# One-hot table lookups of the first macro reordered, with every second table's low part subtracted from a PSUM copy

### Which function is being tuned?

```python
e = jnp.stack([tbl_0[ids[:, 0]], ..., tbl_26[ids[:, 26]]], axis=1)   # 2048 x 27 x 128
dot = jnp.einsum('bnd,bmd->bnm', e, e)
z = flat[:, idx]                      # pairs i < j
h = jnp.concatenate([z, dense_ctx], axis=1)
h = jnp.maximum(h @ W_top1 + b_top1, 0.0)
h = jnp.maximum(h @ W_top2 + b_top2, 0.0)
y = h @ W_top3
```

### What was edited?

The first lookup group is done by a function of its own: all of its first table, as soon as that table's rest is made, and then all of its second. The spreads of ids, the turns of tile 0 and the lookups of the first macro alternate in a new order, and ScalarE and VectorE follow it: a rest is made ahead of the one-hot rows of its group, and ScalarE shifts ids 2 before it rounds table 3. For every second table ScalarE copies the rounded part into PSUM as well (the two banks of the network, idle then), and VectorE subtracts that copy. The ids as floats move to the space of the last table's high part, and a small matrix selects the row to spread. In all later macros the sixth lookup goes ahead of the first tile's turns, on TensorE and in ScalarE's copies; in macros without a sixth lookup ScalarE's order changes too, as the shift of ids 1 of the next macro comes ahead of the copies of turned rows.

```diff
@@ -94,7 +94,6 @@
     assert all(tables[f].shape[0] == ROWS_P * c for f, c in zip(one_hot, CHUNKS)) and N2 == 2
 
 
-    EARLY = 4
     looks = [(m, g) for m in range(MACROS) for g in range(NGR) if g < NGR - 1 or m not in GATHER_ALL]
     look_no = {x: i for i, x in enumerate(looks)}
     first_unit, units = {}, 0
@@ -113,12 +112,15 @@
         rows_due.append(counts[i % RING])
 
 
-    bank_uses = [("look", 0, g) for g in range(EARLY)]
+    bank_uses = [("look", 0, 0), ("look", 0, 1)]
+    for g in range(TG):
+        bank_uses += [("turn", 0, g)] + [("look", 0, g + 2)]
     for m in range(MACROS):
-        bank_uses += [("look", m, 4)] * (m > 0)
+        bank_uses += [("look", m, g) for g in (4, 5) if m > 0 and (m, g) in look_no]
         for h in range(2):
-            bank_uses += [("turn", 2 * m + h, g) for g in range(len(row_groups(2 * m + h)))]
-            after = [(m, 4)] * (m == 0) + [(m, 5), (m + 1, 0), (m + 1, 1)] if h == 0 else [(m + 1, 2), (m + 1, 3)]
+            if m > 0 or h > 0:
+                bank_uses += [("turn", 2 * m + h, g) for g in range(len(row_groups(2 * m + h)))]
+            after = [(m + 1, 0), (m + 1, 1)] if h == 0 else [(m + 1, 2), (m + 1, 3)]
             bank_uses += [("look", *x) for x in after if x in look_no]
     use_of = {u: i for i, u in enumerate(bank_uses)}
 
@@ -131,6 +133,7 @@
             return ctx.enter_context(nc.semaphore(name))
 
         ident = sb("ident", [P, P])
+        group_of_row = sb("group_of_row", [NGR, NGR], f32r)
         shifts = {w: sb(f"shifts{w}", [P, 2]) for w in WIDTHS}
         table_hi = [sb(f"table_hi{k}", [P, CHUNKS[k], DIM], f32r) for k in range(NO)]
         table_lo = [sb(f"table_lo{k}", [P, CHUNKS[k], DIM], f32r) for k in range(NO)]
@@ -163,11 +166,14 @@
 
 
         first_ids = feats_t[0:NGR, 0:2, :].bitcast(i32).rearrange("p c b -> p (c b)")
-        first_ids_f = feats[:, :, :].rearrange("p h i -> p (h i)")[0:NGR, 0:2 * MACRO]
+        first_ids_f = table_hi[NO - 1][:, :, :].rearrange("p c d -> p (c d)")[0:NGR, 0:2 * MACRO]
 
         look = [ctx.enter_context(nc.psum_tensor(f"look{i}", [P, BANK], f32)) for i in range(BANKS)]
         prod = ctx.enter_context(nc.psum_tensor("prod", [P, 2, BANK], f32))
-        mlp = [ctx.enter_context(nc.psum_tensor(f"mlp{i}", [P, BANK], f32)) for i in range(2)]
+        mlp_banks = ctx.enter_context(nc.psum_tensor("mlp", [P, 2, BANK], f32))
+        mlp = [mlp_banks[:, i, :] for i in range(2)]
+
+        high = mlp_banks[:, :, :].rearrange("p i c -> p (i c)")[0:ROWS_P, :].rearrange("p (c d) -> p c d", d=DIM)
 
 
         last_turned = [look[use_of["turn", TILES - 1, g] % BANKS] for g in range(TG)]
@@ -180,6 +186,7 @@
         weights_in = sem("weights_in")
         table_in = [sem(f"table_in{k}") for k in range(NO)]
         hi_made = sem("hi_made")
+        hi_copied = sem("hi_copied")
         lo_made = sem("lo_made")
         first_index_in = sem("first_index_in")
         index_in = sem("index_in")
@@ -330,7 +337,7 @@
 
                 if g >= 2:
                     pe.wait_ge(ids_shifted, g - 1)
-                nc.tensor.matmul(prod[:, g % 2, :], ident[0:NGR, g:g + 1].broadcast_to([NGR, P]), first_ids_f,
+                nc.tensor.matmul(prod[:, g % 2, :], group_of_row[:, g:g + 1].broadcast_to([NGR, P]), first_ids_f,
                                  start=True, stop=True).then_inc(ids_spread, 1)
 
             def turn_rows(t, first=0, last=None):
@@ -366,6 +373,26 @@
                     last.then_inc(hot_used, 1)
                     if quads and quads[u + 1] > quads[u]:
                         products(t, quads[u], quads[u + 1])
+
+            def look_up_first():
+
+                k, n = GROUPS[0]
+                bank = open_bank(("look", 0, 0))
+                for i in range(n):
+                    pe.wait_ge(lo_made, k + i + 1)
+                    for u in range(UNITS[0]):
+                        pe.wait_ge(hot_made, u + 1)
+                        for part in range(2):
+                            c = part * UNITS[0] + u
+                            at = (part * n + i) * MACRO
+                            seen = hot[u % HOTS][0:ROWS_P, at:at + MACRO]
+                            half = bank[:, i * MACRO:(i + 1) * MACRO]
+                            nc.tensor.matmul(half, table_hi[k + i][0:ROWS_P, c, :], seen,
+                                             start=(c == 0 and i == 0), stop=False, skip_group_check=True)
+                            last = nc.tensor.matmul(half, table_lo[k + i][0:ROWS_P, c, :], seen,
+                                                    start=False, stop=(c == CHUNKS[k] - 1), skip_group_check=True)
+                        if i == n - 1:
+                            last.then_inc(hot_used, 1)
 
             def products(t, lo, hi):
                 if lo == 0:
@@ -492,11 +519,10 @@
                     layer3(m - 2)
                 if m > 0:
                     look_up(m, 4)
-                turn_rows(2 * m)
-                if m == 0:
-                    look_up(m, 4)
                 if (m, 5) in look_no:
                     look_up(m, 5)
+                if m > 0:
+                    turn_rows(2 * m)
                 if 1 < m < LAST:
                     layer3(m - 2)
                 if m < LAST:
@@ -514,12 +540,19 @@
                     look_up(m + 1, 2, 2 * m + 1, FIRST_QUADS)
                     look_up(m + 1, 3, 2 * m + 1, THEN_QUADS)
 
-            pe.wait_ge(first_ids_cast, 1)
+            pe.wait_ge(first_ids_cast, 2)
             spread_ids(0)
             spread_ids(1)
-            for g in range(EARLY):
-                look_up(0, g)
-                spread_ids(g + 2)
+            look_up_first()
+            spread_ids(2)
+            spread_ids(3)
+            look_up(0, 1)
+            for g in range(TG):
+                if g + 4 < NGR:
+                    spread_ids(g + 4)
+                turn_rows(0, g, g + 1)
+                if g + 2 < NGR - 1:
+                    look_up(0, g + 2)
             for m in range(MACROS):
                 macro(m)
             turn_tail(0)
@@ -545,7 +578,14 @@
 
             def round_table(k):
                 act.wait_ge(table_in[k], 32)
+                if k == NO - 1:
+                    act.wait_ge(ids_spread, NGR)
                 nc.scalar.copy(table_hi[k][0:ROWS_P, :, :], coming[k]).then_inc(hi_made, 1)
+                if k % 2 == 1:
+                    act.wait_ge(hi_made, k + 1)
+                    if k > 1:
+                        act.wait_ge(lo_made, k - 1)
+                    nc.scalar.copy(high, table_hi[k][0:ROWS_P, :, :].bitcast(f32)).then_inc(hi_copied, 1)
 
             def copy_turned(t, first=0, last=None):
                 for g in range(first, len(row_groups(t)) if last is None else last):
@@ -624,19 +664,18 @@
 
             def macro(m):
                 if m == 0:
-                    copy_turned(0, 0, 3)
-                    round_table(NO - 1)
-                    copy_turned(0, 3)
                     shift_ids(1, 0)
                     copy_looked_up(0, 4)
+                    copy_turned(0, 3)
                 else:
                     pack_both(m - 1)
                     shift_ids(m + 1, 0)
                     copy_looked_up(m, 4)
-                    copy_turned(2 * m)
                 shift_ids(m + 1, 1)
                 if (m, 5) in look_no:
                     copy_looked_up(m, 5)
+                if m > 0:
+                    copy_turned(2 * m)
                 if m < LAST:
                     shift_ids(m + 1, 2)
                     shift_ids(m + 1, 3)
@@ -665,21 +704,25 @@
             round_table(1)
             shift_ids(0, 1)
             round_table(2)
+            shift_ids(0, 2)
             round_table(3)
-            shift_ids(0, 2)
+            copy_looked_up(0, 0)
             round_table(4)
             round_table(5)
-            copy_looked_up(0, 0)
             shift_ids(0, 3)
+            copy_looked_up(0, 1)
+            copy_turned(0, 0, 1)
             round_table(6)
             round_table(7)
-            copy_looked_up(0, 1)
             shift_ids(0, 4)
             round_table(8)
             copy_looked_up(0, 2)
+            copy_turned(0, 1, 2)
             round_table(9)
+            round_table(10)
             shift_ids(0, 5)
             copy_looked_up(0, 3)
+            copy_turned(0, 2, 3)
             for m in range(MACROS):
                 macro(m)
             copy_turned(TILES - 1, TG - 1)
@@ -696,11 +739,16 @@
             dve.wait_ge(first_ids_in, 16)
             nc.vector.tensor_copy(first_ids_f, first_ids).then_inc(first_ids_cast, 1)
             dve.wait_ge(consts_made, N_CONSTS)
+            nc.vector.tensor_copy(group_of_row[:, :], ident[0:NGR, 0:NGR]).then_inc(first_ids_cast, 1)
 
             def make_rest(k):
-                dve.wait_ge(hi_made, k + 1)
-                nc.vector.tensor_tensor(table_lo[k][0:ROWS_P, :, :], coming[k],
```

(19 more changed lines are left out.)

### Where does the old version spend its time?

How to read it: one execution, slowest core, us unless ns; L and a number is a source line. 1 busy time by engine, 2 the same in 40 slices (tenths; PEclk the granted TensorE clock), 3 DMA queues, 4 the chain that set the end, 5 groups by cost and what they waited for, 6 DMA issues and landing times.

```text
span 360.9 us, 13652 instructions
## 1 busy us (share of the span) xinstructions
PE 348.7 (97%) x6180; PEld 312.8 (87%) x6180; DVE 241.5 (67%) x271; ACT 163.3 (45%) x345; POOL 256.3 (71%) x272
## 2 busy tenths in 40 slices
PE   4899999999999999999999999999999999998987
PEld 1778988999999999999899889999999899996876
DVE  4797997889087944989277962889548890971321
ACT  5478636463427444462535535282342734351402
POOL 6788777777777777777777777777777777777300
PEclk9999999999999999999999999999999999999999
DMA  7995448344232423344232522424332442222100
GB/s 208 257 264 133 109 104 224 82 113 118 53 84 82 119 70 81 85 113 112 58 84 57 143 70 53 114 82 119 84 81 55 121 95 53 55 58 56 34 4 1
DMA packets 17545, 35.08 MB, mean 97 GB/s; under 512 B 5778, under 2 KB 7067, under 8 KB 17488
## 3 DMA queue, kind: packets, MB, share of 16 engines
q0 software_dynamic: 8384, 17.19, 19.7%
q1 hardware_dynamic: 8560, 16.76, 17.5%
q10 hardware_dynamic: 544, 0.27, 0.3%
HBM read 34.19 MB, written 0.01 MB: 95 GB/s over the span
## 4 chain that ended last, share of the span: by engine, by line
PE 92%; DVE 5%; ACT 1%; issue 1%; DVEq 0%
PE look L362 25%; PE look L364 22%; PE prod L384 14%; PE mlp L397 11%; PE look L342 7%; PE mlp L403 7%; DVE table_lo L702 3%; PE look L463 2%; PE mlp L392 2%; DVE hot L715 1%; PE prod L333 1%; PE mlp L442 1%; ACT shifted L574 1%; PE look L403 1%; ACT emb L583 0%
## 5 line engine op out<-in xcount | busy, mean ns | idle before, releaser
L313 POOL DMA_INDIRECT rows<-in_tbl,index x262 | 255.3, 974 | 80.9 <-issue 78.3
L715 DVE TENSOR_SCALAR hot<-shifted 125x1056 fp32r<-125x1056 f32 (+3 forms) x185 | 195.6, 1104 | 79.1 <-PE look L364 70.5
L362 PE MATMUL look<-hot,table_hi 125*128 125x256 f32 x690 | 176.9, 295 | 4.0 <-DVE table_lo L702 3.4
L364 PE MATMUL look<-hot,table_lo 125*128 125x256 f32 x690 | 168.4, 282 | 0.0
L362 PEld LDWEIGHTS look<-hot,table_hi 125*128 125x128 f32 x690 | 131.0, 190 | 13.5 <-DVE table_lo L702 7.8
L364 PEld LDWEIGHTS look<-hot,table_lo 125*128 125x128 f32 x690 | 131.3, 190 | 0.2
L574 ACT ACTIVATE shifted<-id_rows,shifts 125x512 f32<-125x512 int32 (+1 forms) x78 | 50.8, 705 | 43.7 <-DVE hot L715 42.4
L583 ACT COPY emb<-look 128x256 f32<-128x256 f32 (+1 forms) x90 | 33.7, 463 | 70.3 <-PE look L364 47.9
L384 PEld LDWEIGHTS prod<-emb 128*26 128x26 f32 x4096 | 44.3, 103 | 13.6 <-issue 2.6
L384 PE MATMUL prod<-emb 128*26 128x26 f32 x4096 | 54.2, 191 | 1.2 <-issue 0.7
L397 PE MATMUL mlp<-feats_t,w_sb 128*128 128x256 f32 x168 | 39.0, 385 | 0.9 <-DVE feats_t L723 0.9
(11 more groups left out here) (52 smaller groups left out, 96.8 us busy)
## 6 DMA issues: line engine op xcount, KB each, us to landing
id_rows<-in_ids_t SPq DMA_DIRECT2D x35, 256.0 KB
rows<-in_tbl,index POOLq DMA_INDIRECT x262
emb<-in_tbl SPq DMA_DIRECT2D x5, 448.0 KB
byj<-in_tbl SPq DMA_DIRECT2D x2, 448.0 KB
w_sb<-in_tbl SPq DMA_DIRECT2D x2, 448.0 KB
emb<-in_tbl SPq DMA_DIRECT2D x1, 560.0 KB
id_rows<-in_ids_t SPq DMA_DIRECT2D x4, 128.0 KB
w_sb<-in_w SPq DMA_DIRECT2D x2, 256.0 KB
```

What stands on the lines that cost most here:

```text
L313: nc.gpsimd.indirect_dma_start(out=rows[r][:, i * DIM:(i + 1) * DIM], out_offset=None, in_=tables[order[first + i]], in_offset=bass.Indire ...
L362: nc.tensor.matmul(half, table_hi[k + i][0:ROWS_P, c, :], seen, start=(c == 0 and i == 0), stop=False, skip_group_check=True)
L364: last = nc.tensor.matmul(half, table_lo[k + i][0:ROWS_P, c, :], seen, start=False, stop=(c == CHUNKS[k] - 1), skip_group_check=True)
L715: nc.vector.tensor_scalar(hot[x % HOTS][0:ROWS_P, 0:pieces * PIECE].rearrange("p (a b) -> p a b", b=PIECE), shifted[use % 2][0:ROWS_P, 0:p ...
```

### How long did it take before?

| | |
|---|---|
| time, median of 3 (lowest to highest) | 362.57 us (362.22 to 362.74) |
| profiled execution: its time, its span | 362.72 us, 360.9 us |
| busy: TensorE, VectorE, ScalarE, GpSimd | 97%, 67%, 45%, 71% |
| granted TensorE clock, mean | 1.0 of full speed |
| chain that ended last: TensorE, VectorE, ScalarE | 92%, 5%, 1% |
| gathers on GpSimd: instructions, mean of one | 262, 974 ns |

### What was expected?

TensorE, busy 97% of the span, was taken to bound the kernel. Start and new wait net +1.2 us, slow matmuls +0.8 and macros 2, 4 and 6 +2.0 gave 366.5 us, range 362.5 to 369.0.

### Did it help?

New time over old: 1.0172, so slower.

| | before | after |
|---|---|---|
| time, median (lowest to highest) | 362.48 us (362.11 to 363.86, 6 runs) | 369.38 us (368.03 to 370.24, 6 runs) |
| ratio to before, 95% interval | | 1.0172 (1.0147 to 1.0198) |
| span of the profiled execution | 360.9 us | 368.3 us |
| transpose of macro 0's first products starts | 53.54 us | 58.26 us |
| transpose of macro 1's second products starts | 110.28 us | 115.74 us |

The change made the kernel slower by 1.7%. The transposes on VectorE serve as marks along the span: 4.7 us are lost before the first of them, 5.5 us by 110 us and 7.4 us at the end.

A forecast was written before the change was run, and what follows sets the result against it.

The forecast's parts named there:

- first term: At the start, lookup 0 begins about 1.2 us earlier and tile 0's transposes fill TensorE gaps: 2.6 us gained together.
- the two waits named: TensorE waiting for lookup 1 in the first macro, and for banks freed by copies of turned rows in macros 2, 4, 6.
- TensorE bounds the kernel, so what is lost at the start stays: Whole span: TensorE is busy 97%, so losses or gains in the first macro or between later lookups stay to the end.
- The new wait: First macro: early shift of ids 2 delays table 3; lookup 1 near 20.0 instead of 16.95, TensorE idle about 3.4 us.
- first two terms: First macro: the gain at the start and the wait ahead of lookup 1, netting +0.8 to +1.4 us.
- Slow matmuls after the gap: First macro, lookup 1: if idle TensorE falls back to its initial slow matmuls, 1.5 us more; +0.8 in the sum.
- Macros 2, 4 and 6 lose 1.0 us each: Shift ahead of copies of turned rows delays fifth turn and next lookup: +3.0 us, perhaps a third hidden, +2.0 in sum.
- Subtracting from PSUM shortens no rest: VectorE's rests get no shorter; gathers may issue sooner, but no TensorE wait names them; no gain in the sum.

### Why the prediction had the direction right and its first term wrong

The forecast was 366.5 us with a range of 362.5 to 369.0; the median was 369.38 us, and 1.0172 times the time before is 368.7 us. The direction and the two waits named were those that the traces showed. The gain that was to offset them did not come, and the loss, forecast as 4.0 us, was 6.2 to 6.9 us.

**The main cause** is ScalarE's order in the first macro: the shift of ids 2 stands ahead of the rounding of table 3, and can only run when all of lookup 0 and a spread behind it are done. Rounding, PSUM copy and rest follow one after another, lookup 1 starts at 21.65 us instead of 16.95, and TensorE, which is busy nearly all the span, never gets these 4.7 us back. With that one swap undone the time is 363.81 us, 1.0005 times that of before, and macro 0's first products are done 5.3 us earlier. The early shift does this harm together with the PSUM copies: with these alone left out and the shift still early, macro 0's first products were done as early (52.96 us) and the kernel took 365.30 us, 1.0064 times the time before. The second cause is ScalarE's order in macros 2, 4 and 6: three waits of 2.9 us in all; put back alone, it gave 365.56 us, also 1.0064. With both orders put back and everything else of the change kept, the kernel took 361.68 us, 0.9957 times that of before.

Point by point:

- *TensorE bounds the kernel, so what is lost at the start stays.* Held: 4.7 us late at macro 0's first products, 5.5 us at macro 1's last, 7.4 us at the end. Of the growth after macro 1, the three later waits add 2.9 us, and the rest of the change gives back about 0.9: with both orders put back, its lead over the kernel before grew from 1.0 to 1.8 us there.
- *The start gains 2.6 us: lookup 0 ends 1.3 us earlier, at 14.4, and the transposes of tile 0 fill gaps.* This step failed in both parts. Lookup 0 did begin 1.7 us earlier (8.39 instead of 10.11), but it ended at 16.6, 0.9 us later than before. The prediction counted a PSUM copy ahead of table 3's rest and none ahead of table 1's. That copy (9.12 to 10.14) holds up rest 1, VectorE makes the last one-hot rows of the group behind rest 1, and lookup 0 stands still from 11.3 to 12.23. The stop cost more than its length: the matmuls came 0.21 us apart until 16.2 us, where a lookup 0 without a stop was at 0.12 us from 11.3 us (rests in SBUF) or 12.2 us (one-hot rows made ahead of rest 1). Making these one-hot rows ahead of rest 1, as the only edit, gave 366.43 us, 1.0073 times the time before, which is 3.6 us less of it. The gaps that the transposes of tile 0 were to fill were hardly there: from lookup 1 to the first transpose TensorE before was busy for 35.90 of 36.59 us (the line below: start and end, length, busy us (instructions), granted clock, DMA share, GB/s), which leaves 0.7 us. The kernel with the early shift alone undone took 35.98 us for this stretch.

```profile
16.95:53.54 36.59, 35.90 (x494) 1.00 0.61 155
```

- *The new wait.* The chain was the forecast one, link by link: spread 16.6, shift 17.10, rounding 18.25, copy 19.33, rest 20.38, lookup 1 at 21.65. From the end of lookup 0 it takes 5.1 us against 5.6 forecast, as the two spreads took 0.7 us instead of 1.1; it was 1.65 us late as a whole because lookup 0 was 2.2 us late. TensorE's gap was 4.4 us. The 3.4 forecast was a slip: the prediction's own times, spread done at 15.5 and lookup 1 at 20.0, make it 4.5, and its first two terms then come to 1.9 us lost and not 0.8 to 1.4.
- *Slow matmuls after the gap, 1.5 us, counted half.* They came: granted clock 0.50 from about 20 to 26.5 us. With the gap filled by idle matmuls the clock stayed at 1.00 and macro 0's first products were done 2.5 us earlier, of which 0.3 us are an earlier table; so the term is 2.1 to 2.2 us, and it should have been counted whole. The Trainium skill, "TensorE: Matmul & The Clock Gate", section "Part 1: The HAM clock gate", names 1.2 GHz for an idle engine and 2.4 GHz for a busy one; the traces agree, with the same 256-column matmul starting every 0.21 us after the gap and every 0.12 us in steady work.
- *Macros 2, 4 and 6 lose 1.0 us each, a third of it hidden.* The size was right and the discount wrong: 2.9 us of waits, none hidden, and 2.85 us gained back between the neighbouring transposes when the copies went first.
- *Subtracting from PSUM shortens no rest.* Held: 1.22 us either way. What it does is to free the gathers: beside a rest of two SBUF operands a gather's issue took 1.70 us, beside the same rest out of PSUM 0.95 and 1.08. The single pairs differ: over the first macro of all eight traces, gathers begun in the first 0.7 us of a rest took 0.95 to 1.97 us out of SBUF (mean 1.67, 32 of them) and 0.94 to 1.33 us out of PSUM (mean 1.11, 22 of them). The Trainium skill, "SBUF — State Buffer", section "SBUF: two separate sides", says that a VectorE operation with two SBUF inputs and a GpSimd operation that reads SBUF lock each other out of a shared pair of ports; the means agree. In the changed kernel no TensorE wait named the gathers. Without the copies one did: the transposes of rows that start at 55.24 us waited 0.8 us for a gather.

What stays open: a TensorE idle time of 0.8 us in the second half of macro 0 (62.90 to 63.74 us), for which the profile names no releaser. It is there in the changed kernel and not in the run with the copies of turned rows put back first, so it may belong to the execution and not to the change. A second such idle time, 0.9 us ahead of 39.20 us, has no releaser either; the kernel before has none like it, and with the early shift, or both orders, undone it is still there (0.9 us). Where the gain of 0.1% to 0.7% with both orders put back comes from was not separated: most of it arises behind macro 0's first products, where its lead grows from 0.2 to 1.8 us. What the slow clock costs is read from one trace each with and without the filled gap: two of the changed kernel's six runs list a mean granted clock of 1.00 and were no faster (369.24 and 369.52 us), but that reading can miss slow matmuls, as the last section shows.

### What carries over to other kernels?

When an engine's in-order work is rearranged, ask of each moved instruction what it waits for and what stands behind it: a shift that only needs a late matmul, put ahead of a rounding that needs nothing but its data, moved that rounding to 18.25 us (it is at 12.92 with this one swap undone) and everything behind it. Count a new copy at every place where it sits in front of something, the first one above all, and ask whether the wait that it makes interrupts an engine that is just getting up to its clock. Before gaps are counted as time to be filled, add them up in the stretch in question: here they came to 0.7 us. A reordering written for one variant of a loop has to be checked in the others: here the order that puts the sixth lookup first cost 2.9 us in the macros that have no sixth lookup.

### What did the runs show of the hardware?

- A short stop at the start kept TensorE slow for far longer than it lasted. Begun at 8.34, 8.20 and 10.11 us (this last the kernel before) and run without a stop, lookup 0 had fast matmuls from 11.3, 12.2 and 13.9 us on. In the five traces where it began at 8.15 to 8.63 us and stopped for 0.5 to 0.9 us, the matmuls got fast only at 15.8 to 16.2 us, or not before its end.
- The granted clock of the profile reads 1.00 from 8 to 16 us, where the matmuls came 0.21 us apart, the spacing that stands beside 0.50 later. At the start of a trace the spacing tells the clock better.
- Idle matmuls whose result is thrown away kept the clock at 1.00 through a wait of 4.4 us and were worth 2.1 to 2.2 us.
